# Two-layer hybrid transformer block on one core: centred norms with logarithm and exponential, token mix by scaled weights, four barriers fewer

### What does this kernel compute?

```python
def _layernorm(x, axis=-1, eps=1e-05):
    m = jnp.mean(x, axis=axis, keepdims=True)
    v = jnp.var(x, axis=axis, keepdims=True)
    return (x - m) / jnp.sqrt(v + eps)

# token mix (_L0_ffn_ref), used twice
x_prev = jnp.concatenate([jnp.zeros((B, 1, C), x.dtype), x[:, :-1, :]], axis=1)
xr = mu_r * x + (1.0 - mu_r) * x_prev
xk = mu_k * x + (1.0 - mu_k) * x_prev
r = jax.nn.sigmoid(jnp.einsum('btc,dc->btd', xr, W_r))
k = jnp.einsum('btc,dc->btd', xk, W_k)
out = r * jnp.einsum('btc,dc->btd', jnp.square(jax.nn.relu(k)), W_v)

# the whole
x = x + attn_a(_layernorm(x))      # 16 heads of 64
x = x + token_mix(_layernorm(x))
x = x + attn_b(_layernorm(x))      # 16 narrow heads, differential, ends in a norm of its own
x = x + token_mix(_layernorm(x))
x = x + linear_block(_layernorm(x))  # convolutions, linear attention, hidden layer, two norms within
x = x + experts(_layernorm(x))     # 8 experts, all computed
x = x + attn_c(_layernorm(x))      # 16 narrow heads, masked
x = x + experts(_layernorm(x))
```

### What does the change do?

The norm multiplies by identity minus 1/128 (the centred value comes from TensorE), ScalarE squares it out of PSUM, TensorE multiplies by the full 1/128 matrix (the variance comes already spread), and ScalarE takes its logarithm and then the exponential of minus half of that; VectorE multiplies the centred value in PSUM by it. The mix scales the two weight matrices once and adds two matmuls into one bank, the second with its columns moved by a token. Four barriers go: after the second attention, its norm, the second mix and the linear block. Three chunks of norm 3 start before the second attention's last projection, norm 4 is interleaved with it, and norm 8 starts within the hidden layer, whose order now alternates between two chunks. Chunk 3 of the first mix and of norm 2, and 15 of the 20 projections of the second attention, move among that attention's first 16 score tiles, which then use two slots of PSUM instead of three. The denominators' transfer at the end of the first attention is split around the loads of the second attention's constant rows. A `keep` step copies three PSUM tiles of norm 9 aside, within the experts.

```diff
-        def ln_mean(pe, i, c, src):
-            nc.tensor.matmul(ln_banks(i, c)[0], k("mean"), ch(src, c), start=True, stop=True).then_inc(sem("ln_mean"), 1)
+        def ln_center(pe, i, c, src):
+            nc.tensor.matmul(ln_banks(i, c)[0], k("center"), ch(src, c), start=True, stop=True) \
+                .then_inc(sem("ln_cent"), 1)
...
         def ln_var(pe, i, c):
             pe.wait_ge(sem("ln_sq"), ln_at(i, c))
-            for j in range(TPC):
-                last = nc.tensor.matmul(ln_banks(i, c)[1][:, j:j + 1], ln_squares(i, c)[:, j * P:(j + 1) * P],
-                                        k("mean")[:, 0:1], start=True, stop=True)
-            last.then_inc(sem("ln_var"), 1)
-        def ln_spread(pe, i, c):
-            pe.wait_ge(sem("ln_rec"), ln_at(i, c))
-            for j in range(TPC):
-                t = TPC * c + j
-                last = nc.tensor.matmul(ln_banks(i, c)[1][:, j * P:(j + 1) * P], rdev[:, t:t + 1].broadcast_to([P, P]),
-                                        k("ident"), start=True, stop=True)
-            last.then_inc(sem("ln_bc"), 1)
-        def ln_pe(pe, i, src, src_ready=None):
+            nc.tensor.matmul(ln_banks(i, c)[1], k("mean"), ln_factor(i, c), start=True, stop=True) \
+                .then_inc(sem("ln_var"), 1)
+        def ln_pe(pe, i, src, src_ready=None, first=0):
...
-                    pe.wait_ge(sem(src_ready), c + 1)
-                ln_mean(pe, i, c, src)
+                    pe.wait_ge(sem(src_ready), first + c + 1)
+                ln_center(pe, i, c, src)
             for c in range(B):
                 ln_var(pe, i, c)
-            for c in range(B):
-                ln_spread(pe, i, c)
...
-        def ln_square(act, i, c, dst):
+        def ln_square(act, i, c):
             act.wait_ge(sem("ln_cent"), ln_at(i, c))
-            nc.scalar.activation(ln_squares(i, c), ch(dst, c), ACT.Square).then_inc(sem("ln_sq"), 1)
+            nc.scalar.activation(ln_factor(i, c), ln_banks(i, c)[0], ACT.Square).then_inc(sem("ln_sq"), 1)
+        def ln_log(act, i, c, kept=False):
+            act.wait_ge(sem("ln_var"), ln_at(i, c))
+            nc.scalar.activation(ln_factor(i, c), ln_factor(i, c) if kept else ln_banks(i, c)[1], ACT.Ln, bias=v("eps")) \
+                .then_inc(sem("ln_log"), 1)
         def ln_root(act, i, c):
-            act.wait_ge(sem("ln_var"), ln_at(i, c))
-            nc.scalar.activation(dev[:, TPC * c:TPC * (c + 1)], ln_banks(i, c)[1][:, 0:TPC], ACT.Sqrt, bias=v("eps")) \
-                .then_inc(sem("ln_std"), 1)
-        def ln_act(act, i, dst):
-            for c in range(B):
-                ln_square(act, i, c, dst)
-            for c in range(B):
+            act.wait_ge(sem("ln_log"), ln_at(i, c))
+            nc.scalar.activation(ln_factor(i, c), ln_factor(i, c), ACT.Exp, scale=-0.5).then_inc(sem("ln_rec"), 1)
...
+        def ln_roots(act, *chunks):
+            for i, c in chunks:
+                ln_log(act, i, c)
+            for i, c in chunks:
                 ln_root(act, i, c)
-        def ln_center(dve, i, c, src, dst):
-            dve.wait_ge(sem("ln_mean"), ln_at(i, c))
-            nc.vector.tensor_tensor(ch(dst, c), ch(src, c), ln_banks(i, c)[0], ALU.subtract).then_inc(sem("ln_cent"), 1)
-        def ln_recip(dve, i, c):
-            dve.wait_ge(sem("ln_std"), ln_at(i, c))
-            nc.vector.reciprocal(rdev[:, TPC * c:TPC * (c + 1)], dev[:, TPC * c:TPC * (c + 1)]).then_inc(sem("ln_rec"), 1)
-        def ln_scale(dve, i, c, dst, g=None, b=None):
-            dve.wait_ge(sem("ln_bc"), ln_at(i, c))
-            last = nc.vector.tensor_tensor(ch(dst, c), ch(dst, c), ln_banks(i, c)[1], ALU.mult)
...
+        def ln_scale(dve, i, c, dst, g=None, b=None, held=False):
+            dve.wait_ge(sem("ln_rec"), ln_at(i, c))
+            last = nc.vector.tensor_tensor(ch(dst, c), ch(dst, c) if held else ln_banks(i, c)[0], ln_factor(i, c), ALU.mult)
             if g:
                 link(dve, last)
                 last = nc.vector.tensor_scalar(ch(dst, c), ch(dst, c), v(g), v(b), ALU.mult, ALU.add)
             last.then_inc(sem("ln_out"), 1)
-        def ln_dve(dve, i, src, dst, g=None, b=None):
-            for c in range(B):
-                ln_center(dve, i, c, src, dst)
...
             pe.wait_ge(sem("a_exp"), UNITS * NGA)
             pe.wait_ge(sem("a_add"), HH * 3)
             for c in range(3):
-                ln_mean(pe, 1, c, x)
-            for c in range(3):
-                ln_var(pe, 1, c)
-            for c in range(3):
-                ln_spread(pe, 1, c)
+                ln_center(pe, 1, c, x)
+            ln_var(pe, 1, 0)
             pe.wait_ge(sem("a_oset"), 2 * NGA)
             pe.wait_ge(sem("a_sums"), 2 * NGA)
+            ln_var(pe, 1, 1)
+            ln_var(pe, 1, 2)
             for c in range(3):
                 mix_rk(pe, 0, c)
+            project_out(NGA - 1)
             for c in range(3):
                 mix_v(pe, 0, c)
-            project_out(NGA - 1)
-            pe.wait_ge(sem("x_done"), 1)
-            ln_mean(pe, 2, 0, x)
+            for c in range(3):
+                pe.wait_ge(sem("x_done"), x_at("mix0", c))
+                ln_center(pe, 2, c, x)
             pe.wait_ge(sem("a_add"), NGA)
-            ln_mean(pe, 1, 3, x)
-            ln_var(pe, 2, 0)
+            ln_center(pe, 1, 3, x)
+            for c in range(3):
+                ln_var(pe, 2, c)
             ln_var(pe, 1, 3)
-            ln_spread(pe, 2, 0)
-            ln_spread(pe, 1, 3)
-            pe.wait_ge(sem("x_done"), 3)
-            ln_mean(pe, 2, 1, x)
             att_b.proj_pe(pe, att_b.jobs()[:att_b.first])
-            mix_rk(pe, 0, 3)
-            ln_var(pe, 2, 1)
-            ln_spread(pe, 2, 1)
-            mix_v(pe, 0, 3)
-            pe.wait_ge(sem("ln_out"), ln_at(2, 1))
-            ln_mean(pe, 2, 2, x)
-            ln_var(pe, 2, 2)
-            pe.wait_ge(sem("x_done"), 4)
-            ln_mean(pe, 2, 3, x)
-            ln_spread(pe, 2, 2)
-            ln_var(pe, 2, 3)
...
             shift(0)
             for g in range(NGA):
                 if g >= 1:
-                    invert(g - 1)
+                    gather(g - 1)
+                    spread(g - 1)
                 if g + 1 < NGA:
                     shift(g + 1)
-            invert(NGA - 1)
+            sp.wait_ge(sem("a_t"), UNITS * NGA)
+            for m in range(2):
+                att_b.rows(sp, m)
+            gather(NGA - 1)
+            for m in range(2, 4):
+                att_b.rows(sp, m)
+            spread(NGA - 1)
             sp.wait_ge(sem("a_invgot"), 32 * NGA)
...
                 jobs = self.jobs()
                 early = len(jobs) - PAIRS
                 if self.masked:
-                    ln_mean(pe, self.ln, 3, x)
-                self.proj_pe(pe, jobs[self.first:early])
+                    ln_center(pe, self.ln, 3, x)
+                    self.proj_pe(pe, jobs[self.first:early])
                 for n in range(2 * PAIRS):
                     pass1(n)
-                    if self.masked and n == 1:
-                        ln_var(pe, self.ln, 3)
-                    if self.masked and n == 4:
-                        ln_spread(pe, self.ln, 3)
-                    if n >= PAIRS:
-                        self.proj_pe(pe, [jobs[early + n - PAIRS]])
+                    if self.masked:
+                        if n == 1:
+                            ln_var(pe, self.ln, 3)
+                        if n >= PAIRS:
+                            self.proj_pe(pe, [jobs[early + n - PAIRS]])
+                    else:
+                        if n == 0:
+                            mix_rk(pe, 0, 3)
+                        if n == 2:
+                            mix_v(pe, 0, 3)
+                        if n == 5:
+                            pe.wait_ge(sem("x_done"), x_at("mix0", 3))
+                            ln_center(pe, self.ln, 3, x)
+                        if n == 7:
+                            ln_var(pe, self.ln, 3)
+                        if n >= 1:
+                            self.proj_pe(pe, [jobs[self.first + n - 1]])
                 for g in range(self.ng):
...
+        def early_norm_pe(pe):
+            pe.wait_ge(att_b.s("exp"), att_b.units)
+            pe.wait_ge(att_b.s("oset"), att_b.ng // 2)
+            for c in range(3):
+                pe.wait_ge(att_b.s("add"), c + 1)
+                ln_center(pe, 3, c, acc_narrow)
+            for c in range(3):
+                ln_var(pe, 3, c)
+        def early_norm_dve(dve):
+            for c in range(3):
+                norm_add(dve, c)
+        def norm_add(dve, c):
+            ln_scale(dve, 3, c, pb[0], "b_gamma", "b_beta")
+            dve.wait_ge(sem("ln_out"), ln_at(3, c))
+            nc.vector.tensor_tensor(ch(x, c), ch(x, c), ch(pb[0], c), ALU.add).then_inc(sem("x_done"), 1)
...
+        mix_now = [w("a_wpost", j * P, P) for j in range(2)]
+        mix_before = [w("a_wpost", (2 + j) * P, P) for j in range(2)]
```

(185 more changed lines are left out.)

275 lines of the change are left out of this document (131 added, 144 removed).

### What does the profiler show before the change?

One profiled execution on the slowest core, in us unless ns is written; L12 is line 12 of the kernel. 1 busy time (PEld: TensorE's weight loads), 2 busy tenths in 40 slices (PEclk: granted clock), 3 DMA queues, 4 the chain that ended last, 5 costly groups with the idle time before them and its releaser, 6 DMA issues. The chain is left out here.

```text
span 1991.3 us, 30898 instructions
## 1 busy us (share of the span) xinstructions
PE 1782.9 (90%) x11403; PEld 756.9 (38%) x11514; DVE 1300.3 (65%) x1718; ACT 974.7 (49%) x1388; POOL 752.7 (38%) x885
## 2 busy tenths in 40 slices
PE   6999999998779899998786879999989997799998
PEld 3343434433422222222554444444432222444443
DVE  5677766772578888994469535555568883456554
ACT  4465666554347777777124222333326775233332
POOL 1577777777030111110005005555431111255554
PEclk9899999999879999999678779999988998799999
DMA  5010110000223321110000001111113210010111
GB/s 223 2 24 24 24 24 14 23 24 25 92 83 121 103 59 51 57 59 28 6 1 0 0 15 35 32 32 35 48 59 102 70 56 23 28 32 32 35 33 32
DMA packets 74511, 87.78 MB, mean 44 GB/s; under 512 B 27432, under 2 KB 50352, under 8 KB 74128
## 3 DMA queue, kind: packets, MB, share of 16 engines
q1 hardware_dynamic: 74384, 86.06, 14.0%
HBM read 64.27 MB, written 21.11 MB: 43 GB/s over the span
## 5 line engine op out<-in xcount | busy, mean ns | idle before, releaser
L1286 DVE TENSOR_REDUCE mx_n<-ps 128x2 f32<-128x1024 f32 x384 | 453.7, 1213 | 46.6 <-PE ps L1171 44.0
L1889 POOL TENSOR_TENSOR arena<-pbuf 128x512 bf16<-128x512 f32 x256 | 290.5, 1136 | 272.8 <-DVE pbuf L1833 272.7
L1771 ACT ACTIVATE pbuf<-ps 128x512 f32<-128x512 f32 x256 | 153.0, 598 | 383.4 <-PE ps L1714 373.4
L831 POOL TENSOR_TENSOR arena<-pbuf 128x512 bf16<-128x512 f32 x256 | 266.7, 1055 | 137.3 <-ACT pbuf L618 137.3
L1833 DVE TENSOR_TENSOR pbuf<-pbuf,ps 128x512 f32<-128x512 f32 x256 | 175.3, 685 | 209.5 <-PE ps L1714 161.4
L1273 ACT ACTIVATE pbuf<-ps 128x1024 f32<-128x1024 f32 x258 | 263.2, 1026 | 77.6 <-PE ps L1183 67.6
L1714 PE MATMUL ps<-arena,moe 128*128 128x512 bf16 (+1 forms) x753 | 286.1, 380 | 1.1
L667 DVE TENSOR_REDUCE mx<-ps 128x1 f32<-128x512 f32 x256 | 174.1, 686 | 115.0 <-PE ps L434 113.2
L618 ACT ACTIVATE pbuf<-ps 128x512 f32<-128x512 f32 x256 | 151.9, 597 | 182.7 <-PE ps L494 181.4
L1199 PE MATMUL ps<-pbuf,arena 128*32 128x256 f32 x2064 | 168.0, 399 | 4.3 <-ACT sq L1254 4.1
L1171 PE MATMUL ps<-arena 50*128 50x512 bf16 x768 | 155.2, 402 | 14.8 <-DVE mx_n L1286 11.0
(11 more groups left out here) (250 smaller groups left out, 2854.8 us busy)
## 6 DMA issues: line engine op xcount, KB each, us to landing
arena<-e_w SPq DMA_DIRECT2D x64, 256.0 KB, 3.1
arena<-n_q SPq DMA_DIRECT2D x96, 96.0 KB
arena<-n_k SPq DMA_DIRECT2D x96, 96.0 KB
std<-a_rec SPq DMA_DIRECT2D x32, 256.0 KB, 3.9
moe<-moe_w SPq DMA_DIRECT2D x1, 6144.0 KB, 23.7
std<-n_rec SPq DMA_DIRECT2D x24, 256.0 KB
n_q<-arena SPq DMA_DIRECT2D x8, 384.0 KB, 2.9
n_k<-arena SPq DMA_DIRECT2D x8, 384.0 KB, 3.1
```

The costliest lines, as they stand in the source:

```text
L831: nc.gpsimd.tensor_tensor(p_low[n % P_SLOTS], p_all[n % P_SLOTS], parts(p_all[n % P_SLOTS])[:, :, 1], ALU.subtract).then_inc(sem("a_rest"), 1)
L1286: nc.vector.reduce_max(mx_n[:, g % 2, at:at + 2], self.slot("d", n), AX.X).then_inc(self.s("max"), 1)
L1889: nc.gpsimd.tensor_tensor(hid_rest[n % 4], hid[n % 4], parts(hid[n % 4])[:, :, 1], ALU.subtract) \
```

### How fast was the old version?

| what | value |
|---|---|
| median of 3 runs (lowest, highest) | 1993.78 us (1983.61, 1995.31) |
| profiled execution: time, span | 1993.74 us, 1991.3 us |
| TensorE matmul busy (share of the span) | 1782.9 us (90%) |
| VectorE busy | 1300.3 us (65%) |
| ScalarE busy | 974.7 us (49%) |
| GpSimd busy | 752.7 us (38%) |
| mean granted TensorE clock | 0.93 of full speed |

### Did it help?

The edit saved 1.0% of the run time.

The changed kernel took 1972.62 us (median of 4 runs, 1970.39 to 1975.69), the kernel before 1994.55 us beside it (4 runs, 1983.61 to 1996.34). The ratio is 0.990, with a 95% interval of 0.986 to 0.993: 22 us faster, or 1.0%. A second timing of the same changed kernel gave 1962.19 against 1986.01 us, ratio 0.987 [0.984, 0.990]. The forecast was 1948 us, 46 us faster, so about half of it arrived.

What follows compares the result with a forecast made beforehand. Around the norms, latencies of handing one 128x512 chunk between TensorE, VectorE and ScalarE set the time. Gains of 23, 8, 8 and 7 us sum to 46, giving 1948 us, range 1928 to 1970.

Steps and rivals of the forecast that it cites:

- The largest term: Second attention's last copy to the end of norm 5: about 50 us instead of 73, a gain of 23 us.
- the other norms' terms: Gains outside the largest stretch: 8 us between the attentions, 8 for norm 8, 7 for norms 0, 6, 7, 9 and 10.
- "if": In the norms on ScalarE: should logarithm and exponential need a table load between them, 1.28 us each time.
- the norm ahead of the experts: Norm 8 starts within the hidden layer and loses a barrier: 8 us gained.
- five other norms: Norms 0, 6, 7, 9 and 10 gain 1 to 2 us each, 7 us together.
- The term between the attentions: From 490.52 to the second attention's first scores, 71 us: 8 less without centerings and shifts, chunk 3 moved into the score phase.
- The slower end of about 2015 us: Projections delay sixteen maxima 2.5 us each (40 us) and slow extra matmuls eat the other gain; chance of slower 0.02.
- The extra fp32 matmuls: In the mixes, two more per product, 16 in all: 15 us or more, largely beside ScalarE's gates.

### Why was the prediction wrong in size?

**Main cause of the outcome.** The kernel is 22 to 24 us faster because three of the four chunks of norm 3, the norm within the second attention, now run in a wait at that attention's end, and because barriers fell behind it. With these three chunks moved back behind the attention, and the rest of the change kept, 12.2 us were lost (1974.39 against 1962.19 us, ratios to the kernel before 0.996 [0.993, 0.999] and 0.987 [0.984, 0.990]). With three of the four dropped barriers back, the stretch from that attention's last copy to the end of norm 5, which holds the norms 3 to 5 and the second mix, grew from 50 or 51 to 57 us in the trace. Over the whole kernel neither the new norm nor the new mix gains when it alone is put into the kernel before: 1.001 [0.998, 1.003] and 1.002 [0.998, 1.005] of its time. Within the stretch the new norm alone saves 5 us (73 to 68), but it costs 3.2 us in the first norm.

**The largest term was right.** The forecast took 23 us out of that stretch, 73 down to 50; it measured 22.1 and 23.0 in the changed kernel's two profiles. A small error hid in it: the stretch began at the last copy, which itself moved back by 3.5 us behind the early chunks' multiplies. Counted from the last reciprocal, before the wait, the gain is 18.6 and 19.5. An overlap is measured from the last point that it can't move.

**The step that failed: the other norms' terms.** The forecast gave 8 us between the attentions, 8 for the norm ahead of the experts and 7 for five other norms. It saw that a table load costs 1.28 us, wrote it behind an "if", and left it out of the sum, as it did the full-width passes. In the traces each norm loads one table ahead of the logarithm and another ahead of the exponential: 28 loads, 36 us, where 11 loads took 14 before; and 52 us of 128x512 passes stand where roots of 128x4 took 10. Over the whole kernel the loads rose from 31 to 44, by 16.7 us, as some outside the norms fell away. The norms' loads and passes lie in the hand-over from engine to engine: in norm 5, 7.2 us pass between the last square and the last exponential, and VectorE waits for 8.3 us.

The test: with a plain copy in the logarithm's place, which takes 21 loads (27 us) away, the kernel took 1944.51 us, ratio 0.978 [0.972, 0.984], where the forecast meant 0.977. Between the attentions 11.0 us are gained instead of 4.4 to 5.9 (forecast 8), and from the end of norm 5 to the experts' first scaling 10.3 us instead of 1.2 to 2.9 (forecast 10 to 12). Not every load was exposed: in norm 5, where one of two went, 0.2 us was gained, as the first lay beside TensorE's variances; in norm 4, where both went, VectorE's wait fell from 8.5 to 6.2 us. In all, taking 27 us of loads away gave 18 to 24 us back, so most of them lay on the path.

That run reaches the forecast's size partly by luck, as its 23 loads are 8 fewer than in the kernel before. At its price the 13 loads that the change added are worth 11 to 15 us, an estimate (13 of 21 times 18 to 24 us): half to two thirds of the 22 to 24 that were missing. The rest isn't traced to one step. And the match isn't one of every part: in that run the large stretch gains 4 us more than forecast, and the third attention happens to be 6 us longer than before.

**The norm ahead of the experts** (norm 8) was to gain 8 us by starting within the hidden layer and losing a barrier. From the layer's last sum to the norm's end the time did fall, from 14.9 to 10.2 us. But the hidden layer, whose order now alternates between two chunks, takes 30.5 us from norm 7's last multiply to that sum instead of 27.7, and the router's first copy comes 5.4 us behind the norm instead of 3.4: nothing is left. Without the logarithm the three are 8.8, 29.0 and 4.6 us, and 6.7 of the 10.3 us that this run gains behind norm 5 lie ahead of norm 7's end.

The Trainium skill has the price and the opposite rule. "ScalarE: Activation LUTs", section "What ACT_TABLE_LOAD costs", gives about 1283 ns a load, and the trace agrees (mean 1283 ns). The same page, section "Table sets: the hidden batching unit", says that a logarithm followed by an exponential needs a single load, as one set holds both; the trace disagrees: all 14 batches show a load ahead of each, 28. By that rule's count of 14 loads the norms would have carried 18 us of loads, an estimate with the trace's 1283 ns, and not 36. The page also adds a drain of about 1380 ns to each switch; no such gap stands in the rows, where a load at 996.77 lasts 1.28 us and the pass starts at 998.07.

**The price was not on ScalarE alone.** In the first norm TensorE idles 5.6 us for the norm's end, where it had idled 0.9; the granted clock of the stretch behind is 0.57 instead of 1.00, the lower of the two levels (1.2 GHz) for most of it, and eight matmuls take 3.75 us instead of 1.97. This norm was to save 1 to 2 us and cost 1.0 and 3.4 more in the two profiles. The loads are only a part of it: with a plain copy in the logarithm's place TensorE still idles 4.0 us there, the granted clock behind is 0.50, and the eight matmuls take 3.75 us.

**The term between the attentions.** The projections that now alternate with the first maxima were named as the way to a slower end. Half of it is real: the first scores came 11.9 us earlier, at 549.57, and the third of the turns (the transposes that close a group's maxima) only 0.9 us earlier, at 604.57. About 11 us of lead went in the second profile too (15.9 and 4.9), and 10 without the logarithm (20.8 and 10.7), so this loss isn't the loads'. It cost the lead, not more: the wait between the first two maxima was 4.0 us, and a wait that long did not come at each. The slower end of about 2015 us that the forecast named doesn't quite follow from its own terms, which give 2011 (1994, with 40 lost and 23 gained).

**The extra fp32 matmuls** were priced at 15 us or more, largely beside ScalarE's gates. The price holds, 19.5 us for the 16. The overlap doesn't: in the second mix VectorE waits 11.9 us for the first chunk's closing product, and TensorE is busy through all of it. With the new mix alone in the kernel before, the mix took 19.3 us instead of 17.4 from the end of its norm to its last sum, with VectorE waiting 13.9 us for TensorE: the extra products cost about what the shifted rows had.

**Left open.** What the full-width logarithm and exponential passes cost by themselves, as no run does without them. How much each barrier is worth, since the total's interval overlaps one of the changed kernel's two. Whether the price of the 21 loads is 18 us or 24, since the changed kernel's two timings differ by that much. And what the new orders of the hidden layer and of the projections cost, which were read from traces and not run apart; the new norm and the new mix were likewise tried only in the kernel before, not taken out of the changed one.

### What carries over to other kernels?

A change of function on ScalarE is priced with its table loads, counted per batch of calls on the path, before any gain is put down: here taking 27 us of them away gave 18 to 24 us back. In a chain that hands one chunk between engines, moving work from VectorE to TensorE or ScalarE (55 us here) gave nothing by itself; filling a wait with independent work, and taking away the barrier that kept it out, does. Measure such an overlap from an event ahead of the wait, since the event behind it moves too.

### What did the runs show of the hardware that was not expected?

- A logarithm followed by an exponential loaded a table each, every time: 28 loads of 1.283 us for 14 batches.
- Taking the logarithms out removed 21 loads instead of 14. The exponential's loads fell from 14 to 7, since a plain copy leaves the table in place; the three chunks of norm 4 right behind norm 3 show no load at all.
- Loads ahead of other functions changed with the norms' own: five outside the norms vanished and one was added, so the whole kernel went from 31 to 44 loads while the norms went from 11 to 28.
- The third attention took 224.0 us in one profile of the changed kernel and 217.1 in another (219.7 before). A stage can differ by 7 us with the same code, so a term of that size needs a second profile.
